# Graph and expert kernel: result rows placed by expert number, their sum loaded in two parts, row scaling on another engine

**Profiler page.** The page is one execution under the profiler, slowest core; times in us unless marked ns, Lnnn a source line. Parts: engine busy times, 40 slices in busy tenths (PEclk is TensorE's granted clock), DMA queues, the critical chain, the costliest instruction groups (busy, mean ns, idle before and its releaser), DMA issues.

```text
span 476.4 us, 15245 instructions
## 1 busy us (share of the span) xinstructions
PE 400.5 (84%) x4319; PEld 335.1 (70%) x4320; DVE 325.9 (68%) x1223; ACT 325.0 (68%) x672; POOL 316.3 (66%) x393
## 2 busy tenths in 40 slices
PE   3768999999999999969989999999999998891000
PEld 3555777778777768758878888888888887790000
DVE  3689988889889777146666777777767676571432
ACT  2446767767676755249889999999999998891000
POOL 7257677677776777607666777776777667684664
PEclk9978999999999999989999999999999999996555
DMA  7839252552524712535555555555665555632998
GB/s 209 232 92 291 75 140 77 157 138 72 140 74 115 200 51 77 172 111 183 171 188 187 176 193 199 190 199 191 198 199 190 192 181 182 200 125 91 332 374 295
DMA packets 65041, 81.71 MB, mean 172 GB/s; under 512 B 8453, under 2 KB 43657, under 8 KB 65001
## 3 DMA queue, kind: packets, MB, share of 16 engines
q1 hardware_dynamic: 47912, 59.18, 40.4%
q0 software_dynamic: 8640, 17.84, 11.1%
q10 hardware_dynamic: 8448, 4.20, 3.0%
HBM read 33.90 MB, written 24.02 MB: 122 GB/s over the span
## 4 chain that ended last, share of the span: by engine, by line
PE 30%; POOL 24%; issue 20%; DMA 8%; SPq 4%; DVE 3%; ACT 1%; POOLq 1%; ACTq 0%; DVEq 0%
POOL routed_parts L504 15%; PE banks L746 8%; PE banks L728 6%; POOL routed_rows L485 5%; DMA w<-routed_parts 4%; PE banks L901 3%; DMA rows<-routed_rows 3%; PE banks L782 3%; POOL meta L512 2%; PE banks L766 2%; PE banks L916 2%; POOL w L519 1%; SPq L349 1%; PE banks L707 1%; DVE x L1365 1%
## 5 line engine op out<-in xcount | busy, mean ns | idle before, releaser
L504 POOL DMA_INDIRECT routed_parts<-y,meta x142 | 139.6, 983 | 71.6 <-issue 51.3
L485 POOL DMA_INDIRECT routed_rows<-row,slots x128 | 126.0, 984 | 57.4 <-issue 34.8
L1343 DVE SCALAR_TENSOR_TENSOR h<-h 128x512 f16<-128x512 f32 x142 | 99.1, 698 | 50.0 <-ACT h L660 47.3
L901 PE MATMUL banks<-xT,w 128*128 128x256 f16 x852 | 117.9, 276 | 2.9 <-ACT h L657 0.9
L916 PE MATMUL banks<-w_t,h 128*128 128x128 f16 x1704 | 107.2, 219 | 1.2 <-DVE h L1343 1.1
L916 PEld LDWEIGHTS banks<-w_t,h 128*128 128x128 f16 x1704 | 101.0, 98 | 3.5 <-DVE h L1343 1.5
L657 ACT ACTIVATE h<-banks 128x512 f32<-128x512 f32 x142 | 83.0, 585 | 21.0 <-PE banks L901 16.9
L660 ACT ACTIVATE h<-h 128x512 f16<-128x512 f32 x142 | 89.5, 630 | 5.0
L901 PEld LDWEIGHTS banks<-xT,w 128*128 x852 | 74.7, 98 | 18.5 <-issue 7.3
L746 PEld LDWEIGHTS banks<-w_s,h_s 128*128 128x128 f32 x512 | 64.1, 191 | 11.3 <-issue 6.5
L746 PE MATMUL banks<-w_s,h_s 128*128 128x128 f32 x512 | 67.4, 278 | 0.0
(11 more groups left out here) (119 smaller groups left out, 470.9 us busy)
## 6 DMA issues: line engine op xcount, KB each, us to landing
w_t<-w SPq DMA_DIRECT2D x71, 320.0 KB
rows<-routed_rows SPq DMA_DIRECT2D x71, 130.0 KB
w<-routed_parts SPq DMA_DIRECT2D x32, 256.0 KB, 4.6
adj_t<-in_adj SPq DMA_DIRECT2D x16, 256.0 KB, 3.1
out<-x ACTq DMA_DIRECT2D x16, 256.0 KB, 4.7
routed_parts<-y,meta POOLq DMA_INDIRECT x142
b_in<-in_L_ffn_b1p SPq DMA_DIRECT2D x8, 256.0 KB
w_in<-in_L_ffn_W1p SPq DMA_DIRECT2D x8, 256.0 KB
```

The source lines that it names most:

```text
L485: pool.indirect_dma_start(routed, bass.IndirectOffsetOnAxis(ap=slots[:, g.slot3, r, j:j + 1], axis=0), row[:, g.slot3, j, r, :], None).the ...
L504: pool.indirect_dma_start(parts, bass.IndirectOffsetOnAxis(ap=meta32[:, t2.slot4, a, 1:2], axis=0), y[:, t2.slot, a, :], None).then_inc(s_ ...
L901: mm = pe.matmul(banks[:, 4 + u, v * TILE:(v + 1) * TILE], w16_at(at, 0, a, 2 * u + v), xT[:, t0.slot, b, 0:TILE], start=m == 0, stop=m == 2)
L1343: dve.scalar_tensor_tensor(out=h16[:, t0.slot, 1, u, :], in0=h[:, u, :], scalar=HS, in1=h16[:, t0.slot, 0, u, :], op0=ALU.mult, op1=ALU.su ...
```

**Timings so far.**

| What | Value |
|---|---|
| Time, median of 3 runs | 477.69 us (477.04 to 478.1) |
| Profiled execution, its own time | 478.13 us |
| Its span | 476.4 us |
| PE, DVE, ACT, POOL busy | 400.5, 325.9, 325.0, 316.3 us |
| POOL, rows scattered into the table (L485, 128 times) | 126.0 us |
| POOL, result rows scattered (L504, 142 times) | 139.6 us |
| ACT, scaling by router weight (L670, 142 times) | 48.3 us |
| POOL, sum of the two parts (L519, 16 times) | 21.3 us |
| DVE, sum with the token (L1365, 16 times) | 13.0 us |
| Loads of the parts | 32 of 256 KB, 4.6 us to landing |

**Task.**

```python
x = x + adj @ (layernorm(x) @ weight) + bias
def ffn(x):                                   # on layernorm(x), D=128, F=512, E=8, K=2
    shared = gelu(x @ W1s + b1s) @ W2s + b2s
    rw = softmax(x @ Wr)
    topw, topi = top_k(rw, 2); topw = topw / sum(topw)
    mask = sum(one_hot(topi, 8) * topw[..., None])
    h = gelu(einsum('bsd,edf->bsef', x, W1p) + b1p)
    priv = einsum('bsef,efd->bsed', h, W2p) + b2p
    return shared + einsum('bsed,bse->bsd', priv, mask)
x = x + ffn(layernorm(x))
```

**Change tried.**

- Of a token's two result rows, the one of the lower expert number now goes to the first half of the result array, and the one of the higher number to the second half. VectorE makes the row numbers (`swapped_ranks`, `row_ids`), ScalarE did.
- The last stage loads the first half once the tiles of experts 0 to 6 are scattered, the second half once the last tile with rows is. Each half has room for all tokens: the first in the memory of the shared expert's activations and of the padding, the second over the weights of experts 0 to 6 and the shared one, whose place comes before that of expert 7. `part_done` holds how many scatters each half waits for.
- Rows and second weights of the last 4 tiles are loaded into slots of their own before tile 4's.
- Scaling by router weight moves from ScalarE to VectorE, one pipeline step earlier.
- The two halves are added one after the other by VectorE; GpSimd's sum is gone.
- The shared expert's output bias is added to each private expert's bias (VectorE, once) in place of a TensorE matmul for each group.

```diff
+LATE_TILES = 4
+LATE_FROM = TILES - LATE_TILES
+PLACE = (*range(EXPERTS - 1), EXPERTS, EXPERTS - 1)
-BLOCKS, SLOTS = GRAPHS // BLOCK, 4
+BLOCKS = GRAPHS // BLOCK
+FIRST_AHEAD = 4
+SUM_ORDER = (*((b, 0) for b in range(FIRST_AHEAD)),
+             *((b + FIRST_AHEAD * (1 - r), r) for b in range(BLOCKS) for r in (1, 0) if b + FIRST_AHEAD * (1 - r) < BLOCKS))
...
+        self.late = isinstance(self.number, int) and self.number >= LATE_FROM
+        self.home, self.loads = (4 + self.number - LATE_FROM, 1) if self.late else (self.slot4, self.quarter + 1)
...
-        h_s = sb("h_s", [128, 2, C, 512])
+        arena = sb("arena", [128, GRAPHS * D])
+        h_s = arena[:, 0:2 * C * 512].rearrange("p (s c n) -> p s c n", s=2, c=C)
+        first_part = arena[:, :].rearrange("p (b d) -> p b d", d=D)
...
-        rows = sb("rows", [128, 4, 2, ROW])
-        w2_t = sb("w2_t", [128, 4, 2 * F + 2 * D], F16)
+        rows = sb("rows", [128, 4 + LATE_TILES, 2, ROW])
+        w2_t = sb("w2_t", [128, 4 + LATE_TILES, 2 * F + 2 * D], F16)
...
+        second_part = w16[:, 0:2 * GRAPHS * D].bitcast(F32).rearrange("p (b d) -> p b d", d=D)
...
             def load_rows(t, col):
-                wait_apart(sp, (t_x_turned, t.number - 3))
-                wait_apart(sp, (t_meta, t.number - 3))
+                if not t.late:
+                    wait_apart(sp, (t_x_turned, t.number - 3))
+                    wait_apart(sp, (t_meta, t.number - 3))
...
-            sp.wait_ge(s_b2_private_in, 16)
-            for n in range(2):
+            sp.wait_ge(s_b2_sum, 2)
+            for n in range(4):
                 load_w2(Tile(0, n), slice(n, n + 1))
...
             for n in range(4):
                 load_rows(Tile(0, n), slice(n, n + 1))
-            for n in range(2, 4):
+            sp.wait_ge(s_w2hi, EXPERTS)
+            sp.wait_ge(s_w2lo, EXPERTS)
+            for n in range(LATE_FROM, TILES):
+                load_rows(Tile(0, n), slice(n, n + 1))
                 load_w2(Tile(0, n), slice(n, n + 1))
-            with sp.Fori(1, TILES // 4) as k:
+            for n in range(4, 8):
+                load_rows(Tile(0, n), slice(n, n + 1))
+                load_w2(Tile(0, n), slice(n, n + 1))
+            with sp.Fori(2, LATE_FROM // 4) as k:
...
-            for n in range(TILES // 4 * 4, TILES):
+            for n in range(LATE_FROM // 4 * 4, LATE_FROM):
                 load_rows(Tile(0, n), slice(n, n + 1))
                 load_w2(Tile(0, n), slice(n, n + 1))
...
+            def wait_for_part(r):
+
+                for n in range(2):
+                    need = sp.value_load(part_done[0:1, 1, r, n:n + 1], min_val=32 * (TOKENS // TILE // 2),
+                                         max_val=32 * ((TILES + 1 - n) // 2))
+                    wait_apart(sp, (s_y_out[n], need))
...
+            wait_for_part(0)
+            for b in range(BLOCKS):
+                wait(s_first_in[b % 2], 16 * (b // 2))
+                sp.dma_start(first_part[:, of_block(b), :], part_v[:, 0, of_block(b), :]).then_inc(s_first_in[b % 2], 16)
+            wait_for_part(1)
+            for b in range(BLOCKS):
+                sp.dma_start(second_part[:, of_block(b), :], part_v[:, 1, of_block(b), :]).then_inc(s_second_in[b], 16)
             for n in range(2):
                 sp.wait_ge(s_y_out[n], 32 * ((TILES + 1 - n) // 2))
-            part_v = parts[0:RANKS * TOKENS, :].rearrange("(r p b) d -> p r b d", r=RANKS, p=128)
-
-            def load_parts(b):
-                wait(s_sum, b.number - SLOTS + 1)
-                for r in range(RANKS):
-                    sp.dma_start(part_t[:, b.slot, r, :, :],
-                                 part_v[:, r, b.graphs, :]).then_inc(s_part_in[b.slot], 16)
...
-            def add_parts(b):
-
-                wait(s_part_in[b.slot], (b.uses + 1) * 32)
-                pool.tensor_tensor(part_t[:, b.slot, 0, :, :], part_t[:, b.slot, 0, :, :], part_t[:, b.slot, 1, :, :],
-                                   ALU.add).then_inc(s_part_sum, 1)
...
-                act.activation(row32[:, g.slot3, :, :, D + 1], row_id[:, g.graphs, :], ACT.Copy).then_inc(s_dest, 1)
...
-                if t2:
-
-                    wait(t_y_b, t2.done)
-                    wait(s_y_out[t2.slot], t2.half * 32)
-                    wait(t_meta, t2.done)
-                    for a in range(2):
-                        last = act.activation(y[:, t2.slot, a, :], y_b[:, t2.slot, a, :], ACT.Copy,
-                                              scale=meta[:, t2.slot4, a, 0:1])
-                    last.then_inc(t_y, 1)
...
-                    pe.matmul(bank_y(0), out_gain[:, :],
-                              b2_16[:, :].rearrange("p (a d) -> p a d", a=1).to_broadcast([64, J, D]), start=True, stop=False,
-                              skip_group_check=True)
...
+            def swapped_ranks(g):
...
+                dve.tensor_tensor(swapped[:, :], top_at[:, :, 0], top_at[:, :, 1], ALU.is_gt).then_inc(s_swapped, 1)
+
+            def row_ids(g):
...
+                for r in range(RANKS):
+                    last = dve.scalar_tensor_tensor(out=row32[:, g.slot3, :, r, D + 1], in0=swapped[:, :],
+                                                    scalar=float(TOKENS * (1 - 2 * r)), in1=row_id[:, g.graphs, r],
+                                                    op0=ALU.mult, op1=ALU.add)
+                last.then_inc(s_dest, 1)
...
                 if t0:
                     low(1)
+                if t1:
+
+                    wait(t_y_b, t1.done)
+                    wait(s_y_out[t1.slot], t1.half * 32)
+                    wait(t_meta, t1.done)
+                    for a in range(2):
+                        last = dve.tensor_scalar(y[:, t1.slot, a, :], y_b[:, t1.slot, a, :], meta[:, t1.slot4, a, 0:1], None,
+                                                 ALU.mult)
+                    last.then_inc(t_y, 1)
...
+            def add_part(b, r):
+                at = slice(b * BLOCK, (b + 1) * BLOCK)
+                if r == 0:
+                    dve.wait_ge(s_first_in[b % 2], 16 * (b // 2 + 1))
+                else:
+                    dve.wait_ge(s_second_in[b], 16)
+                    dve.wait_ge(s_sum, sums_until(b, 0))
+                dve.tensor_tensor(x2[:, at, :], x2[:, at, :], (first_part, second_part)[r][:, at, :], ALU.add).then_inc(s_sum, 1)
+
+            for b, r in SUM_ORDER:
+                add_part(b, r)
```

More of the change, by code:

```diff
@@ L127, in build @@
         row_id = sb("row_id", [128, GRAPHS, RANKS])
+        swapped = sb("swapped", [128, J])
+        part_done = sb("part_done", [1, 2, RANKS, 2], I32)
         bias_f = sb("bias_f", [64, D])
         wg, wg_centered = sb("wg", [128, D]), sb("wg_centered", [128, D])
-        w16 = sb("w16", [128, (EXPERTS + 1) * WSPAN - 2 * D], F16)
+        w16 = sb("w16", [128, (EXPERTS + 1) * WSPAN], F16)
         wr16 = sb("wr16", [128, 2, EXPERTS], F16)
-        b2_f, b2_16 = sb("b2_f", [64, D]), sb("b2_16", [64, D], F16)
+        b2_shared = sb("b2_shared", [128, D])
         w_in = sb("w_in", [128, 2, 2, F])
@@ L186, in build @@
         meta32 = meta[:, :, :, :].bitcast(I32)
-        pad32 = pad[:, :, :, :].bitcast(I32)
+        pad32 = arena[:, 2 * C * 512:2 * C * 512 + PADS * 2 * ROW].bitcast(I32).rearrange(
+            "p (e a r) -> p e a r", e=PADS, a=2)
         bank_z = banks[:, 0, :].rearrange("p (j n) -> p j n", j=J)
@@ L211, in build @@
         s_spare, s_padded = sem("spare_written"), sem("padding_written")
-        s_rows_in = [sem(f"rows_loaded{n}") for n in range(4)]
-        s_w2_in = [sem(f"w2_copied{n}") for n in range(4)]
+        s_rows_in = [sem(f"rows_loaded{n}") for n in range(4 + LATE_TILES)]
+        s_w2_in = [sem(f"w2_copied{n}") for n in range(4 + LATE_TILES)]
         s_y_out = [sem(f"y_scattered{n}") for n in range(2)]
-        s_part_in = [sem(f"parts_loaded{n}") for n in range(SLOTS)]
+        s_second_in = [sem(f"second_part_loaded{n}") for n in range(BLOCKS)]
         s_out = sem("out_stored")
@@ L220, in build @@
         (s_zero, s_rows_zero, s_cpool, s_pad, s_shift, s_w1sum, s_w1hi, s_w1lo, s_w2hi, s_w2lo, s_wr_shift,
-         s_wr_hi, s_wr_lo, s_gb_scaled, s_gb_hi, s_gb_lo, s_b2_scaled, s_b2_hi, s_b2_lo) = (sem(n) for n in (
+         s_wr_hi, s_wr_lo, s_gb_scaled, s_gb_hi, s_gb_lo) = (sem(n) for n in (
              "zeroed", "bias_rows_zeroed", "pool_constants", "padding_ready", "w1_shift", "w1_sum", "w1_high", "w1_low", "w2_high",
-             "w2_low", "wr_shift_s", "wr_high", "wr_low", "gb_scaled", "gb_high", "gb_low",
-             "b2_scaled", "b2_high", "b2_low"))
+             "w2_low", "wr_shift_s", "wr_high", "wr_low", "gb_scaled", "gb_high", "gb_low"))
         (s_adj_turned, s_adjT, s_z, s_zT, s_g, s_x2, s_stats1, s_mom1, s_stats2, s_mom2, s_xs, s_hi, s_lo,
@@ L243, in build @@
         t_meta = sem("tile_meta")
-        s_part_sum, s_sum = sem("part_sum"), sem("sum_ready")
```

(118 more changed lines are left out.)

53 lines of the change are left out of this document (18 added, 35 removed).

**Outcome.** New time over old: 0.9646, so faster.

The changed kernel took 460.91 us (median of 4 runs, 459.61 to 461.89) against 477.37 us for the kernel before on the same chip: a ratio of 0.9646, 95% interval 0.9617 to 0.9676, or 16.5 us. The span of the profiled execution fell from 476.4 to 459.1 us. One execution further down, of the kernel that issues all loads of the lower half at once, took 471.24 us in a slower state and is left out of its ratio.

A forecast was written before the change was run, and what follows sets the result against it. Bytes were taken to bound the closing sum's tail, from which 4.2 MB go; lower loads end near 437, then about 24 us of transfers and a 3 us store give a span near 464. Forecast 465 us, range 456 to 473.

The forecast's parts named there:

- The step that failed: Tile loop: TensorE is busy 59.07 of 60 us, so scaling taken off ScalarE buys little, perhaps 1 us.
- 3.3 us a pair: Lower half of the last stage's loads: two loads of 256 KB in flight, estimated at 3.3 us a pair.
- then 27 us: Last stage after the lower half: 8.4 MB at 340 to 357 GB/s, about 24 us, and a last store of 3 us.
- a step of its own: Upper half's loads: they do not wait for tiles without rows, but the same queue issues them after the lower, near 437.
- eight rounds of lower loads: Lower half's loads: in pairs from near 411, finishing near 437, with the upper part starting then too.
- the 32 adds of VectorE: Last stage: adds of 0.69 us each take 22 us from 432, would allow 457, and stay behind the transfers.
- When the lower half starts: End of the tile loop: tile 66's load waits for tile 63's bias step, so the lower part starts near 411.
- VectorE still fits: Tile loop: VectorE gains about 0.6 us a tile over 42.28 busy us in 60, and still fits.
- The danger named: Tile loop: VectorE's scaling delays the next low part, 0.3 us a tile, 21 us over 71 tiles, time 486; slower 0.05.
- Nothing net: First stage: TensorE loses about 3 us of bias matmuls, VectorE gets three small operations a group, GpSimd's scatters set its end.
- The early load of four tiles: Turn between stages: loading 1.8 MB early may cost 1 us.

**Why the prediction was right, and where it was off.**

465 us was forecast and 460.91 measured, within the range of 456 to 473. The step that failed is the one on the tile loop, which was given 1 us and brought 5 to 6.

**The main cause of the 16.5 us is a shorter last stage.** The last stage loads two halves of the results, the rows of the lower and of the higher expert number, 4.2 MB each. In the changed kernel the lower half is loaded while tiles still run, and the upper half does not wait for the three tiles without rows. With both undone, so that both halves wait for all tiles, the kernel took 469.82 us and not 460.91: 8.9 us. There the stage from its first load to the end was 37.4 us long, against 26.9 from the first upper load on in the changed kernel, so 4.2 MB are worth 10.5 us in it. What each of the two undone things is worth by itself is not shown: an estimate from that run's rows, its loads let go 2.35 us after the last scatter with rows (420.16) and then its 37.4 us, gives a span of 459.9 us without any early lower half, where the changed kernel has 459.1.

The second cause is the place of the scaling by router weight: put back on ScalarE alone it cost 5.9 us, and moved alone into the kernel before it gained 5.2 us. The spans add up as a ladder, in single profiled executions: 476.4 us before, 469.5 with the scaling moved, 467.9 with everything but the early lower loads and the shorter wait of the upper ones, 459.1 in all. The step of 1.6 us lies in the last stage, which starts at 430.42 and at 430.48 us in these two kernels: the sum without GpSimd and its order.

**The last stage, right in size, in part by luck.** The prediction had two lower loads in flight at 3.3 us a pair, an estimate for which it named no row, then the upper half behind them in the same queue, then 27 us. Measured: 3.33 us, the upper loads issued 1.7 us after the last lower one, and 26.9 us. That the upper half waits behind the lower one and not for tiles was a step of its own. It held, but narrowly: with all lower loads let go at once they crowded out the last scatters, the upper half started only 3.0 us earlier, and the time stayed at 461.1 us. Two details missed. The prediction counted eight rounds of lower loads, but the queue is free once the last pair is issued, after seven; that is 3.3 us less, of which the 1.7 us before the upper loads took back a part. And the 32 adds of VectorE were to stay behind the transfers. In fact VectorE waited 1.64 us for the first upper load and for none after it: 28 adds ran without a gap from 435.38 to 452.33, and the stores end 6.8 us later. The DMA engines were full too, at a share of 0.99 to 1.09 from 436 to 450. So which of the two, bytes or adds, sets the 27 us is not separated.

**When the lower half starts, 4 us off.** The prediction said 411; it was 406.9. In the kernel before, the second weights of tile 66, the last load ahead of the lower half, were issued at 408.6 us, so 2.4 us of the miss lie in counting tiles back from the end, where the trace had the issue itself. In the changed kernel that load went out at 404.6, the faster tile loop, and the lower loads 2.25 us after it.

**The tile loop, mis-sized.** The step that failed read TensorE's 59.07 busy us of 60 as proof that the scaling taken off ScalarE buys little, perhaps 1 us. It bought 5 to 6. Busy time did not show the room that was left: in the same window, 300 to 360 us, the changed kernel did 810 matmuls in 59.41 busy us where the kernel before did 785 in 59.07, and ScalarE's instruction counts give 20.5 tiles and 19.8. Over 240 to 420 us TensorE was busy 173.1 of 180 us before and 177.1 after, for 58 tiles and 60.75, 3.10 and 2.96 us a tile.

Why the place of the scaling makes a tile shorter is only in part known. Freeing ScalarE is not enough: with the scaling on VectorE, but one pipeline step later and ahead of the bias step, ScalarE is as free as in the changed kernel and the time was 478.4 us. The traces point at when a tile's results are ready for GpSimd, whose order is scatter, copy of the next row numbers, next scatter; the copy frees the slot for the next load of rows. With the scaling on ScalarE the scatter starts 0.8 us after the scaling ends in 103 of 107 tiles, and in the kernel of 478.4 us TensorE waited 11.7 us for rows, in the changed kernel not at all, from 240 to 420 us. But that kernel also changed the order within the step, so lateness by itself is argued and not shown, and the size (17.5 us on VectorE against 5.9 on ScalarE) stays open.

**VectorE still fits, right.** It was forecast to gain 0.6 us a tile. In the window of 60 us it rose from 42.28 us for 19.8 tiles to 49.61 for 20.5, or 0.3 us a tile; the two scalings of a tile overlap and take 0.47 us together. The danger named, each tile longer by 0.3 us and a time of 486, did not come with the scaling at the end of the step. With it ahead of the bias step it nearly did: 3.26 us a tile in place of 2.96, and 478.4 us.

**The first stage, right at its end.** "Nothing net" was forecast. The last scatter of rows went out at 198.16 and not 200.21 us, and the first tile's rows were turned 1.6 us earlier, but as said the last stage of two kernels that differ in the first one starts within 0.1 us. The early load of four tiles, forecast at 1 us, made TensorE wait 3.8 us for tile 4's rows. Without early tiles that wait is gone, but TensorE then ended at 424.5, against 423.9 in the kernel that has them and loads the lower half late. So in these two executions that wait did not reach the end of the loop, while without early tiles the time was 7.2 us longer: the lower half can start only when the queue has issued the last tile's loads, and it started 9 us later.

**What to carry to other kernels.**

When a last stage is bound by transfers, ask which of its bytes exist before it begins, and whether it waits for work that gives nothing (here three tiles without rows, an estimated 8 us in one run). Results can be placed where an early part is complete early; the copies then take from what still runs. Here about 50 GB/s were in use; beside two 256 KB loads in flight the last scatter came 4.8 us later, beside sixteen 7.9 us. An engine's busy share does not price a move: count items per 100 us, before and after, as busy time can hide room. Where in-order engines are all nearly full, the place of an operation within the pipeline can matter more than whose time it takes. One queue that issues both a stage's loads and the next stage's decides when the next one can start.

**What the runs showed of the hardware.**

GpSimd's scatter of the results took 971 ns on average (240 to 400 us) in both kernels that scale on ScalarE, and 1,076 to 1,106 ns in all that scale on VectorE, also where the scaling's place is all that differs from the kernel before (1,099). Groups by line of GpSimd, with the scaling back on ScalarE:

```profile
L526 POOL DMA_INDIRECT routed_parts<-y,meta x104 | 100.9, 971 | 46.7 <-issue 43.2 <-DMA routed_parts<-y,meta 2.2 <-ACT y L670 1.3
```

In the changed kernel:

```profile
L526 POOL DMA_INDIRECT routed_parts<-y,meta x107 | 118.0, 1103 | 31.8 <-issue 23.3 <-DVE y L1383 6.8 <-DMA routed_parts<-y,meta 1.8
```

The longer scatters are not those that run beside the scaling. Of the 107 in the changed kernel, 65 took 0.97 us on average, and 53 of them overlap the scaling; 42 took 1.32 us, and one of them overlaps it, while all 42 overlap a low part of VectorE. GpSimd's timeline there:

```profile
333.28 1.35 POOL L526 DMA_INDIRECT routed_parts<-y,meta  x1 [0.76 <-DVE y L1383]
334.93 0.96 POOL L526 DMA_INDIRECT routed_parts<-y,meta  x1 [0.30 <-issue]
```

The two scalings of the next tile run from 334.96 to 335.43, beside the short one.

The Trainium skill, SBUF — State Buffer, section "Who interferes with whom", names `tensor_scalar` among the VectorE operations that can take the port pair shared with GpSimd; its section "SBUF: two separate sides" says that GpSimd writes the descriptors of its own DMAs and cannot while it is locked out. Where that happens, the scatters beside the scaling should be the long ones. The trace does not bear this out for the changed kernel, and the cause of the longer scatters stays open. Length and gap together hardly changed, 1.42 us a scatter with the scaling on ScalarE and 1.40 us in the changed kernel.
